# Moving the scores ahead of a bound matmul, the second pv ahead of the scores, and the q transfers to another queue, in a two-layer Perceiver kernel

## The chip, the cores and the metric

The kernel runs on one core of a Trainium2 chip. The metric is device time in microseconds (us), the time of one execution; lower is better. TensorE (PE) does matmuls, VectorE (DVE) and ScalarE (ACT) elementwise work and reductions, GpSimd (POOL) some elementwise work, SyncE (SP) issues most transfers. PSUM, into which TensorE writes, has eight banks of 512 fp32 columns.

## The reference

Two layers work on 128 tokens of width 256. Layer 0 is cross attention over a context of 12544 rows of width 192 (16 heads of 16), a state space block, and attention with eight experts. Layer 1 is cross attention over the same context, a linear attention and a routed feed-forward part. Only the two cross attentions touch the change:

```python
q = (layernorm(x) @ Wq + bq)                 # 128 x 256, 16 heads
k, v = ctx @ Wk + bk, ctx @ Wv + bv          # 12544 x 256 each
s = einsum(q, k) * scale                     # per head 128 x 12544
out = softmax(s) @ v                         # per head
x = x + out @ Wo + bo
```

## The kernel before, in words

The context is taken in 14 chunks of 896 rows (`NCH`, `CK`). For each chunk TensorE projects the keys and the values in fp32, and for each of 16 heads and each half of a chunk it makes one **bound** matmul of 448 columns ("b"), whose row maxima VectorE takes with one reduction; these give a running maximum for each token and head ("m"), which is transposed ("row") and sent by a small transfer into one more row of q. q and k are split into three bf16 parts and stacked on 96 partitions, in six slots of 16: the q stack `qst` is made by six transfers out of `qparts` (after the semaphore `q_split`), the K stack `kst` by twelve transfers a chunk out of `kparts` (function `stack`).

A chunk has seven tiles of 128 rows and two halves of eight heads: 14 **units**. A unit is a **score** step "s" (eight bf16 matmuls of 128 columns into two banks of `st`), "e" (ScalarE takes two exponentials of 128x512 into `pbuf`, one of two halves) and **pv** (eight fp32 matmuls that add value times probability into `ot`). Step pv of a unit waits for its exponentials, the exponentials of unit n wait for pv of unit n - 2, whose half of `pbuf` they overwrite. At a chunk's end ScalarE copies `ot` ("ot"), TensorE transposes it ("o") and VectorE adds it to the total in two operations.

The order of all these steps is written out by hand in `schedule()`, and every engine walks the same list (ScalarE with the first "row" two steps earlier). Each engine executes its own steps strictly in that order. The list is a prologue up to the first score, and then for each chunk c seven **pairs** w = 0 to 6: two pv steps, two scores for the units after next, and between and behind them bound matmuls of the next chunks and single key ("k") or value ("v") projection steps. In a steady pair the order is pv, pv, b, s, b, s, b, b, then k k b (w = 3, 5) or v v b (w = 0, 2), o (w = 1) or the next row (w = 4). w = 6 ends in b b. From chunk 12 on (`single`) the two pv steps are apart: pv, b, s, pv, b, s, b, b, b; and where no bounds are left, pv, s, pv, s.

Bounds, rows, values, keys and o share three PSUM banks in turn (`RING = 3`, assigned by `banks_of`); a step on the ring waits until the step three places before it has been read out. In the prologue keys and values use the four banks of `st` instead, until the first "row" step. Line 584 of the profile is the helper through which most matmuls go, so they are told apart by their tiles: `ring<-arena,qst` is a bound, `st<-qst,arena` a score, `ot<-work,arena` pv, `ring<-warena,wkv` a key projection, `ring<-wkv,warena` a value projection. In the plan "k1" and "k2" are ScalarE's casts of the keys' first and second bf16 parts, and `some(n, c)` takes the next n bounds up to chunk c. The trace counts two records for each fp32 matmul. L1318 is VectorE's reduction, L1054 ScalarE's exponential, L1060 its copy of `ot`, L1019 its read-out of keys, L407 SP's transfers, L564 the q transfers of POOL. `keep_clock(n)` issues n square fp32 matmuls that are never used; `WARM[0]` is their number at the start of the first attention.

## Time and profile before

| | |
|---|---|
| median of 3 runs | 1217.7 us (1211.67 to 1218.07) |
| profiled execution | 1217.7 us, of which the span from the first to the last instruction is 1215.8 |
| mean granted TensorE clock | 0.972 of 2.4 GHz |
| first attention, about | 4 to 500 us |
| second attention, about | 655 to 1135 us |

A row of the order of time reads: start and duration in us, engine, line, operation, tile written and tiles read, shape, number of merged instructions, and in brackets the idle time of the engine just before and what ended it. A matmul's duration holds the time of its way through the array; matmuls overlap, so the time that one takes from the next is the distance of their starts. A row of the stretches reads: stretch and its length, busy us (and instructions) of PE, PEld (weight loads), DVE, ACT and POOL, the mean granted clock as a share of 2.4 GHz, the busy share of the DMA engines, and GB/s.

### The profile page before, as it was taken

Reading aid. Unit: us, or ns where it says so; the run is one execution under the profiler, and the core shown is the slowest. Engines: PE = TensorE matmul, PEld = TensorE weight load, DVE = VectorE, ACT = ScalarE, POOL = GpSimd, SP = SyncE. Lnnn points to the kernel's source line nnn. Section 1 sums busy time; section 2 is a strip of 40 time slices with the busy share of each in tenths; the row PEclk is TensorE's granted clock in tenths of the full one; section 3 lists DMA queues with packets and bytes.
Section 4 is the critical chain, followed back from the end, with each engine's and each line's share of the span. In section 5 each row is a group of like instructions: output and inputs, shape, how many; then the busy total and the mean of one; then the engine's idle time right before and its main releaser. Section 6 shows DMA issues by size and latency. Waiting matters only on the chain.

```text
span 1215.8 us, 30429 instructions
## 1 busy us (share of the span) xinstructions
PE 1113.9 (92%) x12991; PEld 732.4 (60%) x12991; DVE 720.4 (59%) x1356; ACT 707.4 (58%) x1387; POOL 208.8 (17%) x126
## 2 busy tenths in 40 slices
PE   7899999999999999716799999999999999999777
PEld 4456666666666656616697456666566666666565
DVE  3776666666665664588323676656665666674343
ACT  4476666676766658352213466667676676677321
POOL 1231221222221200000001332222222211210000
PEclk9999999999999989858999999999999999999889
DMA  9764444554443360530832954444443444350540
GB/s 207 159 161 120 111 104 119 123 123 97 117 106 102 78 180 3 187 126 1 309 98 56 203 139 106 123 123 113 102 114 102 100 123 120 80 152 3 215 158 5
DMA packets 82904, 144.92 MB, mean 119 GB/s; under 512 B 10056, under 2 KB 72400, under 8 KB 82256
## 3 DMA queue, kind: packets, MB, share of 16 engines
q1 hardware_dynamic: 81488, 142.06, 44.4%
q8 instruction: 103, 1.69, 0.6%
q0 software_dynamic: 384, 0.79, 0.4%
q14 instruction: 33, 0.27, 0.1%
q10 hardware_dynamic: 896, 0.12, 0.1%
HBM read 64.64 MB, written 0.15 MB: 53 GB/s over the span
## 4 chain that ended last, share of the span: by engine, by line
PE 64%; DVE 17%; ACT 11%; issue 4%; DMA 3%; SPq 1%; ACTq 0%; DVEq 0%
PE ring L584 35%; PE st L584 16%; PE ot L584 12%; DVE mpart L1318 7%; ACT work L1054 5%; DVE arena L1457 1%; ACT arena L1019 1%; ACT arena L1030 1%; ACT work L1060 1%; DVE work L1342 1%; DMA warena<-ctxT 1%; SPq L407 1%; DVE work L1338 1%; DMA qst<-rowb 1%; DMA arena<-rows 1%
## 5 line engine op out<-in xcount | busy, mean ns | idle before, releaser
L1318 DVE TENSOR_REDUCE mpart<-ring 128x1 f32<-128x448 f32 x896 | 529.9, 621 | 306.1 <-PE ring L584 301.6
L1054 ACT ACTIVATE work<-st 128x512 f32<-128x512 f32 x784 | 407.1, 603 | 97.3 <-PE st L584 96.5
L584 PE MATMUL ring<-arena,qst 96*128 96x448 bf16 x896 | 284.8, 358 | 4.6 <-DVE mpart L1318 3.9
L584 PE MATMUL st<-qst,arena 97*128 97x128 bf16 x3136 | 241.5, 220 | 4.2 <-DMA qst<-rowb 3.0
L584 PE MATMUL ot<-work,arena 128*17 128x128 f32 x6272 | 235.4, 276 | 7.4 <-issue 0.8
L584 PEld LDWEIGHTS st<-qst,arena 97*128 97x128 bf16 x3136 | 206.9, 98 | 45.6 <-ACT work L1054 6.3
L541 POOL TENSOR_TENSOR arena<-arena 128x896 f32<-128x896 f32 x52 | 98.1, 1886 | 563.6 <-ACT arena L1026 563.4
L584 PEld LDWEIGHTS ot<-work,arena 128*17 128x17 f32 x6272 | 143.7, 97 | 81.0 <-ACT work L1054 37.9
L584 PEld LDWEIGHTS ring<-arena,qst 96*128 96x128 bf16 x896 | 79.9, 98 | 112.8 <-issue 73.2
L584 PE MATMUL ring<-wkv,warena 128*128 128x256 f32 (+1 forms) x616 | 124.9, 400 | 2.4
L584 PE MATMUL ring<-warena,wkv 64*128 64x448 f32 (+1 forms) x352 | 119.8, 576 | 0.6 <-DVE mpart L1318 0.6
L548 POOL TENSOR_TENSOR arena<-arena 128x896 bf16<-128x896 f32 x52 | 98.2, 1888 | 61.8 <-ACT arena L1030 59.8
L584 PEld LDWEIGHTS ring<-wkv,warena 128*128 128x128 f32 (+1 forms) x616 | 84.9, 187 | 39.2 <-DVE mpart L1318 16.8
L1037 ACT COPY arena<-ring 128x512 f32<-128x512 f32 x88 | 42.6, 536 | 87.5 <-PE ring L584 87.5
L1019 ACT ACTIVATE arena<-ring,cols_sb 128x448 f32<-128x448 f32 x88 | 51.0, 631 | 67.0 <-PE ring L584 67.0
L584 PEld LDWEIGHTS ring<-warena,wkv 64*128 64x128 f32 (+1 forms) x352 | 42.9, 186 | 60.1 <-DVE mpart L1318 29.8
L1026 ACT CAST arena<-arena 128x896 bf16<-128x896 f32 x56 | 53.9, 968 | 1.0 <-DMA arena<-arena 0.9
L1030 ACT CAST arena<-arena 128x896 bf16<-128x896 f32 x56 | 52.9, 945 | 2.6 <-DVE arena L1303 2.6
L1338 DVE TENSOR_TENSOR work<-work,alpha 128x512 f32<-128x512 f32 x28 | 19.1, 684 | 42.0 <-PE ring L751 42.0
L560 POOL MEMSET work<- 48x448 f32 x2 | 0.9, 466 | 226.4 <-DVE small L1526 226.1
L584 PE MATMUL st<-arena,consts_sb 128*128 128x128 f32 x64 | 11.1, 354 | 31.1 <-DVE arena L1461 31.1
L584 PE MATMUL st<-warena,wkv 128*128 128x448 f32 (+1 forms) x96 | 32.8, 571 | 3.4 <-DMA wkv<-L_wkv 1.9
(285 smaller groups left out, 774.3 us busy)
## 6 DMA issues: line engine op xcount, KB each, us to landing
arena<-arena SPq DMA_DIRECT2D x336, 224.0 KB, 3.8
arena<-ffn_W SPq DMA_DIRECT2D x16, 1024.0 KB, 13.1
warena<-ctxT SPq DMA_DIRECT2D x60, 224.0 KB, 4.7
warena<-ctxT SPq DMA_DIRECT2D x26, 448.0 KB, 3.9
arena<-f SPq DMA_DIRECT2D x2, 4096.0 KB, 25.0
arena<-scratch_bc SPq DMA_DIRECT2D x1, 2048.0 KB, 6.7
arena<-rows SPq DMA_DIRECT2D x1, 1792.0 KB, 7.1
wkv<-L_wkv SPq DMA_DIRECT2D x8, 128.0 KB, 5.7
```

The costliest lines, as they stand in the source:

```text
L407: sp.dma_start(dst, src).then_inc(sem(name), 16)
L541: nc.gpsimd.tensor_tensor(ktf[:, m * CK:(m + 1) * CK], ktf[:, m * CK:(m + 1) * CK], kparts[:, 0, m * CK:(m + 1) * CK], ALU.subtract).then_ ...
L548: nc.gpsimd.tensor_tensor(kparts[:, 2, m * CK:(m + 1) * CK], ktf[:, m * CK:(m + 1) * CK], kparts[:, 1, m * CK:(m + 1) * CK], ALU.subtract) ...
L584: return nc.tensor.matmul(o, l, r, start=start, stop=stop, **kw)
L1019: nc.scalar.activation(ktf[:, m * CK + hf * HALF:m * CK + (hf + 1) * HALF], SPOT[BANKS[step][0]][:, 0:HALF], ACT.Identity, bias=bk[:, m:m + 1]
L1026: nc.scalar.copy(kparts[:, 0, n * CK:(n + 1) * CK], ktf[:, n * CK:(n + 1) * CK]).then_inc(*signal(f"{lay}_k1_done"))
L1030: nc.scalar.copy(kparts[:, 1, n * CK:(n + 1) * CK], ktf[:, n * CK:(n + 1) * CK]).then_inc(*signal(f"{lay}_k2_done"))
L1037: nc.scalar.copy(vv[:, c % VBUFS, 2 * n:2 * n + tiles, :, 0:HD], SPOT[BANKS[step][0]][:, 0:tiles * D].rearrange("p (t h d) -> p t h d", t= ...
L1054: nc.scalar.activation(pbuf[:, n % 2, half * 512:(half + 1) * 512], st[:, 2 * (n % 2) + half], ACT.Exp).then_inc(*signal(f"{lay}_exp_done"))
L1060: nc.scalar.copy(ots[:, :], ot[:, :]).then_inc(*signal(f"{lay}_ot_out"))
L1318: V.reduce_max(mpart[:, 2 * h + hf:2 * h + hf + 1], ring[:, BANKS[step][0], 0:HALF], AX_X).then_inc(*signal(f"{lay}_b_max"))
L1338: V.tensor_tensor(oacc[:, :, :], oacc[:, :, :], alpha[:, c % 2].rearrange("p (h o) -> p h o", o=1).broadcast_to([P, H, VW]), ALU.mult).the ...
```

## The change

It has four parts. The first attention starts with 16 unused square matmuls instead of 6. The prologue's bound matmuls come in groups of four and two instead of threes, eight come in a row ahead of the last value steps, and the first row step moves ahead of the last two value steps. In the main loop the first bound of each pair moves behind the first score, and the two pv steps are never apart. The six q transfers are issued by SP, ahead of the first K stack, instead of by POOL.

```diff
-WARM = (6, 2)
+WARM = (16, 2)
...
-    plan += pair("v", 0, 0) + pair("v", 0, 2) + pair("k", 1, 0) + pair("k", 1, 2) + [("k1", 1, 0)]
-    plan += some(3, 0) + [("v", 1, 0), ("k1", 1, 1)] + some(3, 0) + [("v", 1, 1), ("k2", 1, 0)]
-    plan += some(3, 0) + [("v", 1, 2)] + some(3, 0) + [("v", 1, 3), ("k2", 1, 1)]
-    for kind, k in (("k", 0), ("k", 2), ("v", 0)):
-        plan += some(3, 0) + [(kind, 2, k)] + some(3, 0) + [(kind, 2, k + 1)]
-    plan += some(2, 0) + pair("v", 2, 2) + [("row", 0, 0)]
-    plan += some(4, 1) + score(0) + some(1, 1) + score(1) + some(2, 1)
+    plan += pair("v", 0, 0) + pair("v", 0, 2) + pair("k", 1, 0) + pair("k", 1, 2) + [("k1", 1, 0)] + some(4, 0)
+    plan += [("v", 1, 0), ("k1", 1, 1)] + some(2, 0) + [("v", 1, 1), ("k2", 1, 0)] + some(4, 0)
+    plan += [("v", 1, 2)] + some(2, 0) + [("v", 1, 3), ("k2", 1, 1)] + some(4, 0)
+    plan += [("k", 2, 0)] + some(2, 0) + [("k", 2, 1)] + some(4, 0)
+    plan += [("k", 2, 2)] + some(2, 0) + [("k", 2, 3)] + some(8, 0)
+    plan += pair("v", 2, 0) + [("row", 0, 0)] + pair("v", 2, 2) + some(2, 1) + score(0) + some(2, 1) + score(1)
+    plan += some(3, 1)
...
-            sums = [("pv", c, 2 * w), ("pv", c, 2 * w + 1)] + [("ot", c, 0)] * (w == UNITS // 2 - 1)
-            single = c >= NCH - 2
-            plan += sums[:1] if single else sums
+            plan += [("pv", c, 2 * w), ("pv", c, 2 * w + 1)]
+            if w == UNITS // 2 - 1:
+                plan.append(("ot", c, 0))
...
-            plan += some(1, limit) + score(c * UNITS + 2 * w + 2) + (sums[1:] if single else [])
-            plan += some(1, limit) + score(c * UNITS + 2 * w + 3)
-            plan += some(n - 2 - made, limit)
+            plan += score(c * UNITS + 2 * w + 2) + some(1, limit) + score(c * UNITS + 2 * w + 3)
+            plan += some(n - 1 - made, limit)
...
+                sp.wait_ge(*done_of(f"{lay}_q_split"))
+                for s, part in enumerate(Q_SPLIT):
+                    load(qst[s:SLOTS * HD:SLOTS, 0].rearrange("l (h m) t -> l h (m t)", m=KC),
+                         qparts[:, part].rearrange("p m t -> p (m t)"), f"{lay}_qst_in")
...
-                pool.wait_ge(*done_of(f"{lay}_q_split"))
-                for s, part in enumerate(Q_SPLIT):
-                    pool.dma_start(qst[s:SLOTS * HD:SLOTS, 0].rearrange("l (h m) t -> l h (m t)", m=KC),
-                                   qparts[:, part].rearrange("p m t -> p (m t)")).then_inc(sem(f"{lay}_qst_in"), 16)
```

## Rows read from the trace of the kernel before

**Rows 1.** The page: busy time by engine, and the costliest group (mean ns of one).
```profile
PE 1113.9 (92%) x12991; PEld 732.4 (60%) x12991; DVE 720.4 (59%) x1356; ACT 707.4 (58%) x1387; POOL 208.8 (17%) x126
...
L1318 DVE TENSOR_REDUCE mpart<-ring 128x1 f32<-128x448 f32 x896 | 529.9, 621 | 306.1 <-PE ring L584 301.6
```

**Rows 2.** Busy time of each engine in three stretches, granted clock, DMA share, GB/s.
```profile
176.80:210.00 33.20, 32.90 (x419) 20.18 (x417) 20.85 (x39) 22.56 (x44) 7.55 (x4) 1.00 0.46 113
448.00:455.00 7.00, 6.63 (x64) 4.18 (x65) 2.41 (x4) 3.26 (x6) 0.00 (x0) 0.52 0.01 4
1107.80:1129.30 21.50, 20.95 (x439) 14.49 (x437) 2.27 (x7) 19.92 (x39) 0.00 (x0) 1.00 0.01 3
```

**Rows 3.** Order of time, a steady pair: start, us, engine, line, tiles, [idle before].
```profile
177.82 1.29 PE L584 MATMUL ot<-work,arena 128*17 128x128 f32 x32
...
179.03 0.36 PE L584 MATMUL ring<-arena,qst 96*128 96x448 bf16 x1
...
179.23 0.61 PE L584 MATMUL st<-qst,arena 97*128 97x128 bf16 x8
...
179.44 2.44 DVE L1318 TENSOR_REDUCE mpart<-ring 128x1 f32<-128x448 f32 x4 [0.71 <-PE ring L584]
...
179.68 0.35 PE L584 MATMUL ring<-arena,qst 96*128 96x448 bf16 x1
...
180.32 0.54 PE L584 MATMUL ring<-arena,qst 96*128 96x448 bf16 x2
...
180.75 2.72 PE L584 MATMUL ring<-warena,wkv 128*128 128x448 f32 x8
```

**Rows 4.** Waits of 176.8 to 210: in total, times, longest.
```profile
PEld ring L584 <- DVE mpart L1318: 2.1, 6, 0.4
```

**Rows 5.** Order of time, from w = 6 to w = 0.
```profile
183.53 1.16 ACT L1019 ACTIVATE arena<-ring,cols_sb 128x448 f32<-128x448 f32 x2 [1.20 <-PE ring L584]
...
185.40 0.60 ACT L1060 COPY work<-ot 128x512 f32<-128x512 f32 x1
...
185.88 2.08 ACT L1054 ACTIVATE work<-st 128x512 f32<-128x512 f32 x4
...
186.64 1.78 PE L584 MATMUL ot<-work,arena 128*17 128x128 f32 x32
...
188.36 0.36 PE L584 MATMUL ring<-arena,qst 96*128 96x448 bf16 x1
...
189.04 2.06 ACT L1054 ACTIVATE work<-st 128x512 f32<-128x512 f32 x4 [0.26 <-PE st L584]
```

**Rows 6.** Order of time, w = 2.
```profile
198.44 2.21 DVE L1318 TENSOR_REDUCE mpart<-ring 128x1 f32<-128x448 f32 x4
...
199.64 2.62 PE L584 MATMUL ring<-wkv,warena 128*128 128x256 f32 x12
```

**Rows 7.** Order of time, a pair of chunk 0.
```profile
65.13 1.07 PE L584 MATMUL ot<-work,arena 128*17 128x128 f32 x32
...
66.13 0.36 PE L584 MATMUL ring<-arena,qst 96*128 96x448 bf16 x1
...
68.49 0.36 PE L584 MATMUL ring<-arena,qst 96*128 96x448 bf16 x1 [0.28 <-DVE mpart L1318]
```

**Rows 8.** Order of time, the last eight units of the second attention.
```profile
1120.40 8.88 ACT L1054 ACTIVATE work<-st 128x512 f32<-128x512 f32 x16 [0.47 <-PE st L584]
```

**Rows 9.** Order of time, both prologues.
```profile
3.94 2.93 PE L584 MATMUL ot<-consts_sb 128*128 128x128 f32 x12 [3.94 <-DMA cols_sb<-cols]
...
11.56 4.62 PE L584 MATMUL st<-warena,wkv 128*128 128x448 f32 x14 [1.89 <-DMA wkv<-L_wkv]
...
38.31 0.99 PE L584 MATMUL st<-warena,wkv 128*128 128x448 f32 x2 [1.24 <-DMA warena<-ctxT]
...
660.77 10.22 SPq L407 DMA_DIRECT2D arena<-arena  x12
...
662.45 3.14 POOL L564 DMA_DIRECT2D qst<-qparts  x6 [5.17 <-DVE qparts L1299]
```

## The prediction

> **What bounds the kernel now.** The page comes first, with the share of busy time of each engine and the groups of its fifth part [rows 1]: TensorE is busy for 92% of the span, VectorE for 59%, ScalarE for 58%. The reader is to see that nothing but TensorE is near its limit on average, and that VectorE's work is 896 reductions of 128x448, one for each bound matmul. Next comes the table by stretches [rows 2]. A steady chunk of the attention takes 33.2 us, TensorE is busy for 32.9 of them at a granted clock of 1.00, and nearly all of the kernel is 28 such chunks. The last stretch of an attention, with no bound matmuls left, has ScalarE busy for 19.9 of 21.5 us and DMA nearly idle: there ScalarE's exponentials set the pace. In the order of time [rows 3] one pair of units in a steady chunk reads so: two pv steps, bound b1, score, b2, score, b3 and b4, then the key matmuls. TensorE takes its steps strictly in the plan's order, so a step that waits stops everything behind it.
>
> **The main loop: one bound matmul moves behind the next score.** Instructions, bytes and sizes stay as they are; 28 chunks keep their 32 bound matmuls each. Before, a pair is pv pv b1 s b2 s b3 b4 X; after, pv pv s b1 s b2 b3 b4 X, where X is the next step on the ring of three PSUM banks (key, value, row or o). X takes b2's bank, so it can't start before b2 is reduced.
> - Counted from b1 at 179.03 [rows 3]: its reduction starts 0.41 later, b2 is issued at 0.65, b3 at 1.29, X at 1.72. A reduction lasts 0.62 [rows 1]. b2's therefore ends at 0.65 + 0.41 + 0.62 = 1.68, and X starts 0.04 behind it. The stream itself (a bound is about 0.20, a score 0.45) would reach X at 1.74. The two coincide. That the release was close is seen in the waits [rows 4]: in this chunk six weight loads of that line waited 0.35 each on average for a reduction.
> - After, b1 stands one score (0.45) later behind the pv pair. b2 is still 0.65 behind b1, but b3 and b4 follow at once and reach X at about 1.25. X still can't start before 1.72. The stream has lost its cover and X is 0.45 later than before, in every pair that has an X.
> - Nothing on TensorE gives it back except waits on ScalarE in the next pv pair, which the earlier score shortens. A bare pv pair lasts 1.00 (65.13 to 66.13) [rows 7]. The one at 177.82 took 1.21 [rows 3]: 0.20 comes back there.
> - By pairs w of the plan: w = 0, 3 and 5 lose 0.45 each, 1.35. w = 4 loses 0.45 - 0.20 = 0.25. w = 1 ends in o, whose two VectorE operations hold up the reductions of w = 2 until 198.44; the value step waits for the second of them until 199.64 [rows 6]. Moving this chain by hand, o is 0.45 later, about 0.1 of pv wait goes, and the reductions of w = 2 end 0.33 later again: 0.66 for the two. w = 6 has no X and the next pv pair waits for ScalarE.
> - That last wait stays. ScalarE evacuates keys from 183.53 (and casts), copies ot at 185.40 and has exponentials from 185.88 to 187.96 [rows 5] without a gap. Its chain starts at the key matmuls' end, which the scores' place doesn't move, so the pv pair from 186.64 to 188.36 ends as late as before behind it. Gain 0.
>
> Sum: 1.35 + 0.25 + 0.66 = 2.26 us a chunk. Chunks 1 to 10 of both attentions: 20 x 2.26 = 45.2. Chunk 11 has the same pairs, with one bound more in w = 3, so that the small operations that end a chunk on VectorE hold back w = 4 already; I take 0.2 off, 2.05, twice: 4.1. In chunk 0 five to seven bounds share a pair, and the sixth comes 2.36 behind the first (66.13 to 68.49) [rows 7], as three reductions must be over; it becomes 0.45 - 0.11 = 0.35 later in four pairs, and w = 4 and 5 add 0.7: 2.1, twice, 4.2. Bounds of this term: 4 pairs of 0.45 with nothing for o and row, 36, and six full ones, 54, for chunks 1 to 10.
>
> **The end: pv no longer alternates with scores.** From chunk 12 on, pv s pv s becomes pv pv s s. In the last nine pairs ScalarE is the bound: 16 exponentials in 8.88 [rows 8], 0.555 each, 2.22 a pair. After, the last exponential of a pair must be followed by the end of pv, a score, and only then the next exponential. The first step took 0.40 (exponentials end 187.96, next step 188.36), the second 0.48 (score 0.20 behind 188.36, exponential at 189.04) [rows 5]: ScalarE idles 0.88. Four exponentials back to back take 2.08 [rows 5]: a pair is 2.96. 18 units are nine pairs of four exponentials, 9 x 2.06 to 2.2 and eight gaps of 0.88 (a little more behind the ot copy and the row): 26 to 27 against 21.5 [rows 2], +4.4 to +5.7, taken as 5.0, twice: 10. In chunk 12's first four pairs bounds fill the gap: +0.6, twice, 1.2. Bounds: nothing if pv's last part is hidden, and 0.88 x 20 = 18.
>
> TensorE then idles for a third of each pair. The rows: in the last stretch, where it hardly pauses, the granted clock is 1.00, 2.4 GHz; at 448 to 455 in the first attention it is 0.52, nearly the lower level [rows 2]. I keep full clock, as its pauses here are below 1.1 us each. The Trainium skill's "TensorE: Matmul & The Clock Gate", section "A second HAM failure mode: psum-queue depth-cycling", reports a kernel in which short, frequent pauses between groups of matmuls made the clock swing. Neither row here shows that for pauses this short; by the rule the end would be dearer, which is a rival below.
>
> **The prologue.** (1) Ten more warm-up matmuls in the first attention. Six took 2.93 us, 0.49 each, [rows 9], so 2.5 (half that time each) to 4.9 later; the keys' first tails waited 1.89 for weights at 11.56, which hides most. At 38.31 TensorE still waited 1.24 for the context of chunk 2, so DMA sets that point: +1.0, bounds 0 and 4. (2) The six q transfers leave POOL's queue for SP's, ahead of the K stack. POOL issued them in 3.14 at 662.45 and nothing there waited for it. SP began its stack at 660.77 and will now wait for the split of q (662.4) and issue six transfers first, so the stack starts nearly 5 us later in the second attention; the first bound there and two later context loads stand behind it. I take +0.6, bounds 0 and 4, for DMA has slack before the first bound there. POOL's gain is worth nothing. (3) Bounds in fours and twos beside chunk 1's and 2's projections: the fourth waits for the first reduction, +0.6 over four groups. Eight in a row are paced by VectorE, 0.53 each (4 in 2.21) [rows 6], about 1.8 longer than the stream; but row 0 goes out before two value steps, whose 2.5 us cover its transfer. They meet: +0.1, then +0.4 at the first pv pair. Prologues together: +3.5, bounds -2 and +9.
>
> **Sum.** 45.2 + 4.1 + 4.2 + 10 + 1.2 + 3.5 = 68. The profiled execution took 1217.7 (span 1215.8), which is also the median of the three runs. Forecast 1217.7 + 68 = 1286 us, +5.6%. Its own range is 1265 to 1303.
>
> **Rivals.**
> - *Earlier scores pay.* The waits of pv for ScalarE go: 0.72 in the pair at 186.64 (1.72 instead of 1.00), 0.20 and about 0.1, 1.04 a chunk, for 24 chunks 25 us: 1193. It decides if ScalarE can start w = 6's exponentials earlier. Against it: ScalarE has no gap from 183.53 on [rows 5]. Chance 0.05.
> - *Nothing moves:* VectorE idles enough for the stall to vanish and the end stays hidden, 1218. Within 0.5% (6 us) is about what a measurement can tell from no change. Against it: X coincides with its release already [rows 3, 4]. 0.04.
> - *Only the ends pay:* X isn't held by b2, and 3.5 + 10 + 2 remain, 1234. 0.10.
> - *Stalls and ScalarE's waits overlap:* the 1.04 a chunk goes as X gets later, 1217.7 + 68 - 25 = 1261. Against it: ScalarE's chain starts behind X. 0.10.
> - *The clock falls in the last stretch.* TensorE's 1.9 a pair (1.00 + 2 x 0.45) becomes 3.8 at 1.2 GHz, 0.86 above 2.96, for 18 pairs 15 us: 1301. It decides if pauses of 1 us in 3 are enough. The page named above speaks for it. 0.12.
> - The forecast: 0.59.
>
> **How the numbers follow.** Faster 0.05, same 0.04 + 0.01 for a sum that happens to cancel, slower 0.90. The range 1255 to 1306 holds the forecast, the overlap and the clock, 0.81; it leaves out the three others.
>
> **What would show it.** A steady chunk of about 35.5 us instead of 33.2; in each, X still 1.72 behind b1, and b1 1.45 behind the start of pv instead of 1.0; TensorE's waits for the reduction up by some 0.4 in each of six pairs; the pv pair after w = 6 as long as before. At the end, ScalarE gaps of about 0.9 after every fourth exponential and 26 us instead of 21.5. In the second attention, the first K transfer at 665 to 666. The prediction is wrong if chunks stay at 33.2, if X comes less than 1.72 behind b1, or if the clock falls to 0.5 in stretches.

## The result and the profile after

The changed kernel takes 1280.9 us (median of 4 runs, 1278.75 to 1282.37) against 1216.4 for the kernel before in the same comparison (4 runs, 1211.67 to 1218.07): ratio 1.0535, 95% interval 1.0501 to 1.0571, slower. The profiled execution has a span of 1282.0 us against 1215.8, 66.2 more. The line numbers have moved by one or two: L583 is the helper, L1317 the reduction, L1053 the exponential, L1018 the read-out of keys, L1059 the copy of `ot`, L711 the row, L750 o, L406 SP's transfers.

The page of the kernel after, its parts 1, 4 (the chain of work that ended last) and 5:

```profile
PE 1140.0 (89%) x13011; PEld 735.0 (57%) x13011; DVE 712.5 (56%) x1356; ACT 704.9 (55%) x1387; POOL 202.1 (16%) x114
...
PE 57%; DVE 24%; ACT 10%; issue 5%; DMA 2%; SPq 2%; DVEq 0%; ACTq 0%
...
L1317 DVE TENSOR_REDUCE mpart<-ring 128x1 f32<-128x448 f32 x896 | 518.8, 620 | 370.0 <-PE ring L583 364.2
```

Part 4 of the page of the kernel before:

```profile
PE 64%; DVE 17%; ACT 11%; issue 4%; DMA 3%; SPq 1%; ACTq 0%; DVEq 0%
```

VectorE's busy time hardly moves [rows 1], and its share of the span falls. Yet its share of the chain that ended last goes from 17% to 24%, and the reduction's own from 7% to 16%. An engine can enter the chain while it does less: what counts is that TensorE now stands still until it is done.

The stretches of the kernel after (columns as in [rows 2]): a steady chunk and the last stretch of the second attention, which answer to the first and third of [rows 2]:

```profile
182.80:218.29 35.49, 33.64 (x418) 20.41 (x418) 20.59 (x39) 22.60 (x44) 7.53 (x4) 1.00 0.43 105
...
1170.60:1196.40 25.80, 23.26 (x425) 12.97 (x426) 2.06 (x7) 19.00 (x39) 0.00 (x0) 1.00 0.01 2
```

From one row step to the next a steady chunk takes 35.49 us, in every chunk of both attentions, against 33.27 before. Measured alike, from the last row step to the end of the last copy of `ot`, the end of an attention takes 26.36 instead of 21.46. The granted clock is 1.00 in both stretches.

The order of time of the kernel after, the same pair as [rows 3]:

```profile
189.09 1.07 PE L583 MATMUL ot<-work,arena 128*17 128x128 f32 x32
...
190.09 0.62 PE L583 MATMUL st<-qst,arena 97*128 97x128 bf16 x8
...
190.55 0.35 PE L583 MATMUL ring<-arena,qst 96*128 96x448 bf16 x1
...
190.74 0.61 PE L583 MATMUL st<-qst,arena 97*128 97x128 bf16 x8
...
190.94 2.33 DVE L1317 TENSOR_REDUCE mpart<-ring 128x1 f32<-128x448 f32 x4 [1.05 <-PE ring L583]
...
191.19 0.80 PE L583 MATMUL ring<-arena,qst 96*128 96x448 bf16 x3
...
192.26 2.72 PE L583 MATMUL ring<-warena,wkv 128*128 128x448 f32 x8 [0.28 <-DVE mpart L1317]
```

b1 stands 1.46 behind the start of pv, where it stood 1.21 behind it [rows 3]: 0.45 later by the score, 0.21 earlier because this pv pair has lost its wait for ScalarE. The keys come 1.71 behind b1, as before (1.72), but now with a wait of 0.28 for the reduction written at their row. The waits of one steady chunk, 188.88 to 224.37, say the same for the other pairs (total, times, longest; [rows 4] has 2.1, 6, 0.4):

```profile
PEld ring L583 <- DVE mpart L1317: 4.9, 13, 0.5
...
PE ring L583 <- DVE mpart L1317: 1.1, 4, 0.3
```

The four are the key and value steps; the row step (L711) and o (L750) have lines of their own, with a wait of 0.3 each. So TensorE now stands still ahead of each of the six X of a chunk.

From w = 6 to w = 0, as [rows 5]:

```profile
195.03 1.16 ACT L1018 ACTIVATE arena<-ring,cols_sb 128x448 f32<-128x448 f32 x2 [2.08 <-PE ring L583]
...
197.38 2.08 ACT L1053 ACTIVATE work<-st 128x512 f32<-128x512 f32 x4
...
198.15 1.78 PE L583 MATMUL ot<-work,arena 128*17 128x128 f32 x32
...
199.86 0.62 PE L583 MATMUL st<-qst,arena 97*128 97x128 bf16 x8
```

The pv pair takes 1.71 until the next step, as before (1.72): ScalarE's read-out of keys, copy and exponentials follow each other from 195.03 as they did from 183.53.

And the end of the second attention:

```profile
1185.33 1.07 PE L583 MATMUL st<-qst,arena 97*128 97x128 bf16 x16
...
1185.82 2.06 ACT L1053 ACTIVATE work<-st 128x512 f32<-128x512 f32 x4 [0.89 <-PE st L583]
...
1186.47 1.88 PE L583 MATMUL ot<-work,arena 128*17 128x128 f32 x32
...
1188.78 2.07 ACT L1053 ACTIVATE work<-st 128x512 f32<-128x512 f32 x4 [0.89 <-PE st L583]
```

Four exponentials, then 0.89 in which ScalarE waits for a score: a pair is 2.96, at full clock. The 0.89 is idle time of ScalarE; TensorE works in it (the end of pv and a score).

Last the second attention's start, which answers to the fourth and fifth of [rows 9]:

```profile
693.94 3.82 SPq L406 DMA_DIRECT2D qst<-qparts  x6
697.81 8.26 SPq L406 DMA_DIRECT2D arena<-arena  x12
...
707.37 0.74 PE L583 MATMUL ring<-arena,qst 96*128 96x448 bf16 x3 [2.18 <-DMA arena<-arena]
```

The K stack stands behind the q transfers, and the first bound waits 2.18 for it.

**Where the 66.2 us of the span lie**, by distances between the row steps, the last copies of `ot` and the end of each attention: chunks 1 to 10, 2.22 each, 44.4 in both attentions; chunk 0, from 24.95 and 26.37 to 28.31 twice, 5.3; chunk 11, from 31.09 to 32.84, 3.5; chunk 12, from 26.75 to 24.07 in the first attention and from 21.66 to 23.03 in the second, -1.3; the end, from 20.87 to 25.77 twice, 9.8. Together 61.7 (chunk c is taken from its row step to the next chunk's, the end up to the start of the last copy). Outside these, 1.2 lie ahead of the first row step, 4.4 between the end of the first attention and the second's first row step, and -1.3 behind the second.

### The profile page after: what moved, and what is told of

Read it like the earlier page. It is cut to its first block, busy times and chain, and to the rows that moved or that the text cites. A ratio compares the mean times of both kernels' runs of the same rounds, so it can differ in the third digit from the quotient of the medians.

```text
span 1282.0 us, 30469 instructions
## 1 busy us (share of the span) xinstructions
PE 1140.0 (89%) x13011; PEld 735.0 (57%) x13011; DVE 712.5 (56%) x1356; ACT 704.9 (55%) x1387; POOL 202.1 (16%) x114
## 3 DMA queue, kind: packets, MB, share of 16 engines
q8 instruction: 103, 1.69, 0.6%
## 4 chain that ended last, share of the span: by engine, by line
PE 57%; DVE 24%; ACT 10%; issue 5%; DMA 2%; SPq 2%; DVEq 0%; ACTq 0%
PE ring L583 28%; DVE mpart L1317 16%; PE st L583 13%; PE ot L583 12%; ACT work L1053 6%; SPq L406 2%; DVE arena L1456 1%; PE ring L750 1%; ACT arena L1018 1%; DMA warena<-ctxT 1%; ACT arena L1029 1%; ACT work L1059 1%; DMA arena<-rows 1%; PE ring L711 1%; DVE arena L1436 1%
## 5 line engine op out<-in xcount | busy, mean ns | idle before, releaser
L1317 DVE TENSOR_REDUCE mpart<-ring 128x1 f32<-128x448 f32 x896 | 518.8, 620 | 370.0 <-PE ring L583 364.2
L1053 ACT ACTIVATE work<-st 128x512 f32<-128x512 f32 x784 | 404.6, 606 | 100.6 <-PE st L583 99.2
L583 PE MATMUL ring<-arena,qst 96*128 96x448 bf16 x896 | 267.4, 357 | 14.9 <-DVE mpart L1317 11.1
L583 PE MATMUL ot<-work,arena 128*17 128x128 f32 x6272 | 232.1, 275 | 9.4 <-ACT work L1053 0.6
L583 PE MATMUL st<-qst,arena 97*128 97x128 bf16 x3136 | 238.2, 219 | 1.1 <-DMA qst<-rowb 1.1
L583 PEld LDWEIGHTS st<-qst,arena 97*128 97x128 bf16 x3136 | 190.8, 98 | 59.3 <-issue 41.0
L583 PEld LDWEIGHTS ot<-work,arena 128*17 128x17 f32 x6272 | 144.6, 97 | 79.4 <-ACT work L1053 46.1
L583 PEld LDWEIGHTS ring<-arena,qst 96*128 96x128 bf16 x896 | 79.1, 98 | 140.8 <-DVE mpart L1317 88.2
L583 PE MATMUL ring<-wkv,warena 64*128 64x256 f32 (+1 forms) x640 | 130.0, 400 | 12.1 <-DVE mpart L1317 12.1
L583 PE MATMUL ring<-warena,wkv 64*128 64x448 f32 (+1 forms) x352 | 119.8, 576 | 11.9 <-DVE mpart L1317 11.9
L583 PEld LDWEIGHTS ring<-wkv,warena 64*128 64x128 f32 (+1 forms) x640 | 88.4, 187 | 47.3 <-DVE mpart L1317 24.0
L1018 ACT ACTIVATE arena<-ring,cols_sb 128x448 f32<-128x448 f32 x88 | 50.9, 630 | 100.3 <-PE ring L583 100.3
L583 PEld LDWEIGHTS ring<-warena,wkv 64*128 64x128 f32 (+1 forms) x352 | 42.9, 186 | 69.0 <-DVE mpart L1317 34.0
L583 PE MATMUL st<-arena,consts_sb 128*128 128x128 f32 x64 | 11.2, 355 | 30.6 <-DVE arena L1460 30.6
L583 PE MATMUL ot<-consts_sb 128*128 128x128 f32 x218 | 31.3, 299 | 3.9 <-DMA cols_sb<-cols 3.9
```

The costliest lines, as they stand in the source:

```text
L583: return nc.tensor.matmul(o, l, r, start=start, stop=stop, **kw)
L1018: nc.scalar.activation(ktf[:, m * CK + hf * HALF:m * CK + (hf + 1) * HALF], SPOT[BANKS[step][0]][:, 0:HALF], ACT.Identity, bias=bk[:, m:m + 1]
L1053: nc.scalar.activation(pbuf[:, n % 2, half * 512:(half + 1) * 512], st[:, 2 * (n % 2) + half], ACT.Exp).then_inc(*signal(f"{lay}_exp_done"))
L1317: V.reduce_max(mpart[:, 2 * h + hf:2 * h + hf + 1], ring[:, BANKS[step][0], 0:HALF], AX_X).then_inc(*signal(f"{lay}_b_max"))
```

## The experiments

The parts alone come first, then the mechanism, then the other direction. Each kernel is compared with the kernel before, timed beside it on the same chip. Ratios stand with their 95% interval; they can differ in the last digits from the quotient of the medians. Each kernel was profiled once.

**1. The main loop's order alone**, in chunks 0 to 11; all else is the kernel before.

```diff
-            plan += some(1, limit) + score(c * UNITS + 2 * w + 2) + (sums[1:] if single else [])
+            plan += (some(1, limit) if single else []) + score(c * UNITS + 2 * w + 2) + (sums[1:] if single else [])
             plan += some(1, limit) + score(c * UNITS + 2 * w + 3)
-            plan += some(n - 2 - made, limit)
+            plan += some(n - 1 - single - made, limit)
```

> The kernel before with the main-loop order alone: the first bound matmul of each pair behind the first score, in chunks 0 to 11 of both attentions; prologue, queues and the end as before. Theory 1, the next ring step is held by the reduction of b2: a steady chunk 35.5 us instead of 33.27 (2.22 more), with X 1.72 behind b1 in every pair; chunk 0 about 2 more; in all 22 x 2.2 + 4 = 52 us, ratio 1.043, 1268. Theory 2, the slower chunk needs the new prologue or the new place of the q transfers (another state of the banks or of the transfers at the loop's start): chunk below 34, ratio below 1.02. Theory 3, the stream itself is slower when three bounds follow each other: the same time as theory 1, but X without a wait for the reduction ahead of it.

1267.5 us, ratio 1.0405 [1.0373, 1.0436], against 1217.5. Its steady chunk is 35.49, that of the whole change to the hundredth. b1 and the keys of a pair w = 5:

```profile
188.89 0.35 PE L584 MATMUL ring<-arena,qst 96*128 96x448 bf16 x1
...
190.60 2.72 PE L584 MATMUL ring<-warena,wkv 128*128 128x448 f32 x8 [0.28 <-DVE mpart L1318]
```

The keys come 1.71 behind b1, after a wait of 0.28 for the reduction. That is theory 1; theory 2 needed a chunk below 34, and theory 3 keys without that wait. Moving one bound behind one score, with nothing added, is three quarters of the loss.

**2. The end alone:** the two pv steps are never apart.

```diff
-            single = c >= NCH - 2
+            single = False
```

> The kernel before with pv steps never apart (the flag single false), all else as before. Theory 1, ScalarE idles 0.88 us between the last exponential of a pair and the next: pairs of 2.96 instead of 2.22, about 5 us at the end of each attention and 0.5 in chunk 12's first four pairs; 10 to 12 us in all, ratio 1.009, 1228. Rival, the clock falls with the pauses: granted clock of 0.5 in the last stretches and 20 us or more, ratio 1.016. Rival, the end is hidden by the first attention's wait for the row transfer: that attention gains nothing and the sum is 5.

1226.7 us, ratio 1.0065 [1.0046, 1.0084]. From the last row step to the last copy of `ot` it takes 25.8 in both attentions instead of 20.87, with the same 0.89 in front of every four exponentials. The ratio makes 8 us (5.6 to 10.2), so twice 4.9 is inside the interval. In this trace chunk 12 of the first attention is 2.7 shorter (24.02), as in the kernel after. In the kernel before, that chunk has a stretch at a granted clock of 0.52 [rows 2] and, at 448.37, a wait of 2.10 for the transfer of the row. The wait isn't what the new end takes away: this kernel waits 2.39 for the same transfer, at 453.3, and has no low clock in the chunk.

The length of this chunk goes with the clock in all the traces. With some 7 us at the lower clock it takes 26.7 to 27.5 (the kernel before, kernels 1, 7, 11, 12), with about half of that 24.4 to 25.5 (3, 4, 8), with none 23.4 to 24.5 (the kernel after, 2, 5, 6, 9, 10). Kernels 5, 9 and 10 have the old end and no low clock there, so it doesn't take the new end to be rid of it.

**3. The prologue's order alone.** The six lines of the plan ahead of the loop are those of the kernel after.

```diff
-    plan += some(3, 0) + [("v", 1, 0), ("k1", 1, 1)] + some(3, 0) + [("v", 1, 1), ("k2", 1, 0)]
...
+    plan += [("v", 1, 0), ("k1", 1, 1)] + some(2, 0) + [("v", 1, 1), ("k2", 1, 0)] + some(4, 0)
...
+    plan += pair("v", 2, 0) + [("row", 0, 0)] + pair("v", 2, 2) + some(2, 1) + score(0) + some(2, 1) + score(1)
+    plan += some(3, 1)
```

> The kernel before with the prologue's plan alone: bounds in fours and twos, eight in a row, the row step ahead of two value steps. Theory 1, the waits of the fourth bound and of the eight: first score 0.5 to 1 later behind the first bound in each attention, chunk 0 unchanged, 2 to 3 us in all, ratio 1.002. Theory 2, the pauses between the eight bounds also drop TensorE's clock in the first attention as the changed kernel's trace shows at 50 us: value steps of chunk 2 there take 4.5 instead of 2.9 us, 1.6 more, 4 us in all. Rival: the row step's earlier place wins more than the eight cost, ratio below 1.

1217.2 us, ratio 1.0005 [0.9987, 1.0023] (10 runs): no change that can be told, though theory 1's 1.002 is inside the interval too. Theory 2's lower clock isn't in the trace, which has full clock up to 449 us. The trace does show moves that nearly cancel in the first attention: its first row step is at 51.57 instead of 52.86, and its chunk 0 takes 26.49 instead of 24.95. In the second, the way from the first bound to the first row step is 25.03 instead of 23.80, as in the kernel after (25.05).

**4. The warm-up matmuls alone.**

```diff
-WARM = (6, 2)
+WARM = (16, 2)
```

> The kernel before with 16 instead of 6 unused matmuls at the start. Theory 1: the transposes come about 3 us later (9.8 instead of 6.7), the 1.9 us of waiting for weights hides most, the first bound comes 0 to 0.5 later as the transfers set it, and the whole is the same within 0.5 us, ratio 1.000. Rival: the delay of 0.7 us of the key projections lives on to the end, ratio 1.0006. Neither can be told from the time; the trace tells by the first bound (28.02 before, 28.5 in the changed kernel) and the first score (55.3 before).

1215.0 us, ratio 0.9982 [0.9965, 0.9999] (10 runs): if anything a gain of 2 us. In the kernel before TensorE waits 1.89 for the keys' weights, until 11.56 [rows 9]; here the key matmuls run from 11.88 with no wait, and the first bound comes at 28.14 instead of 28.02. So the ten matmuls lie for the most part in a wait that is there anyway. Nothing at the start comes earlier; in the profiled execution the gain is the 1.9 us by which chunk 12 of the first attention is shorter, with less low clock (kernel 2).

**5. The q transfers alone:** they leave POOL's queue for SP's, as in the change.

```diff
+                sp.wait_ge(*done_of(f"{lay}_q_split"))
+                for s, part in enumerate(Q_SPLIT):
+                    load(qst[s:SLOTS * HD:SLOTS, 0].rearrange("l (h m) t -> l h (m t)", m=KC),
+                         qparts[:, part].rearrange("p m t -> p (m t)"), f"{lay}_qst_in")
...
-                pool.wait_ge(*done_of(f"{lay}_q_split"))
```

> The kernel before with the six q transfers issued by SP ahead of the first K stack, all else as before. Theory 1, the K stack is late in the second attention: the first bound there waits about 2.2 us for the stack, as it does in the changed kernel (2.18), and nothing gets it back, 2 us in all or 3 with the first attention, ratio 1.002. Rival, it also makes the later context loads late and TensorE waits again before the first score: 4 us and more. Rival, DMA was the limit there anyway: 0.

1217.9 us, ratio 1.0013 [0.9995, 1.0031]. SP's queue and the first bound in its trace:

```profile
662.85 3.83 SPq L407 DMA_DIRECT2D qst<-qparts  x6
666.73 7.71 SPq L407 DMA_DIRECT2D arena<-arena  x12
...
675.12 0.74 PE L584 MATMUL ring<-arena,qst 96*128 96x448 bf16 x3 [1.01 <-DMA arena<-arena]
```

The stack starts at 666.73, 5.96 later than at 660.77 [rows 9]; in the kernel after it starts at 697.81, which is 666.97 when the 30.84 by which the first attention ended later are taken off. The forecast had 665 to 666. It costs the first bound a wait of 1.01 here (expected 2.2), less than a measurement of the whole can tell.

**6. Both halves of the order, without the rest:** the loop of the kernel after, ahead of it the kernel before. The edits are those of 1 and 2 together.

> The kernel before with the whole main loop of the kernel after: its order in chunks 0 to 11 and pv pv s s in chunks 12 and 13. Alone, the order cost 50 us (1267.5) and the end 8 (1226.7, ratio 1.0065). If the two only add, 1275. If they act together in chunk 12, where bounds lie behind an order that has none of its own cover left, each last stretch is 1 to 1.5 dearer, 1278, and chunk 12 to 13 shows it. The remaining 3 to 6 us up to 1281 are then the prologue's and the queue's together. If it comes out at 1281, these two cost nothing in company either.

1281.8 us (6 runs, 1277.78 to 1287.10), ratio 1.0546 [1.0520, 1.0572]. That is as much as the whole change costs; by the two ratios prologue, warm-up and queue add -1 us, with some 5 us either way. It is also more than its halves (1.0405 and 1.0065 make 1.047). One us of the excess has a place: chunk 12 of the second attention takes 23.03, as in the kernel after, where the loop alone has 22.01 and the end alone 21.48, before 21.66. Another 4.4 lie where no edit is, from the end of the first attention to the first row step of the second: 201.9 against 197.47. The stretches show why, first this kernel, then the kernel before, from the end of the first attention to the first bound of the second:

```profile
529.00:707.10 178.10, 134.94 (x833) 116.50 (x832) 95.59 (x164) 51.82 (x142) 4.21 (x8) 0.85 0.43 138
```

```profile
499.70:673.40 173.70, 127.94 (x833) 110.83 (x833) 95.58 (x164) 51.82 (x142) 4.23 (x8) 0.89 0.44 142
```

The same 833 matmuls at a lower mean clock. In the other kernels with this code the stretch is 173.7 (kernels 1, 4, 9 and 12) to 177.6 (kernel 10), and it goes with the time at the lower clock: 37 to 40 us of it in the kernel before and in those four, 51 to 54 in kernels 6, 10 and 11. Kernel 12 holds the edits of kernel 10 and is 3.9 shorter here. That speaks against an effect of the edits; with one profile of each kernel it isn't shown. The kernel after has 176.9 there at 0.89, 3.2 more than before, of which 2.18 are the wait for the K stack.

**7. and 8. Short reductions**, in the kernel before and in the kernel after. Each reduction reads 64 of the 448 columns, and the exponentials are taken of zero times the score, so that neither kernel computes the attention. An exponential lasts 603 ns on average in the kernel before with and without this edit.

```diff
-ring[:, BANKS[step][0], 0:HALF], AX_X
+ring[:, BANKS[step][0], 0:64], AX_X
...
-ACT.Exp)
+ACT.Exp, scale=0.0)
```

> The kernel before with each of the 896 reductions taken over the first 64 of 448 columns, and the exponentials of zero times the score so that they stay finite: part of the maxima and the scores' values are left out, all instructions and their order stay. Theory 1 (the ring step is held by the reduction of b2, and before it was covered by the stream): steady chunk 33.2 as before, 0.1 or 0.2 less where o or a row waited; chunk 0 some 2 us shorter. Theory 3 (the stream sets it): the same. It is the base for the next kernel.

> The changed kernel with the same short reductions (first 64 of 448 columns, exponentials of zero times the score). Theory 1, the release by the reduction is what costs: X follows the last bound at once, and a steady chunk falls from 35.49 to the 33.0 to 33.2 of the kernel before with short reductions. Theory 3, the stream of three bounds behind a score is slower in itself (weight loads not covered): the chunk stays at 35.3 to 35.5. In between, half and half. The ends keep their 2.96 a pair in either.

1192.8 us for before (2 runs, 1191.06 and 1194.50; ratio 0.9810 [0.9765, 0.9856]) and 1216.3 for after (8 runs, 1213.54 to 1221.38; ratio to the kernel before 1.0004 [0.9984, 1.0025]). The change costs 23.5 us with short reductions and 65 with whole ones. About 10 of the 23.5 are the two ends (26.56 instead of 21.55 each), the rest lies mainly in the chunks. The pair of w = 5 in each, first before, then after, both with short reductions:

```profile
207.89 0.36 PE L584 MATMUL ring<-arena,qst 96*128 96x448 bf16 x1
...
209.56 2.62 PE L584 MATMUL ring<-warena,wkv 128*128 128x448 f32 x8
```

```profile
210.69 0.35 PE L583 MATMUL ring<-arena,qst 96*128 96x448 bf16 x1
210.88 0.61 PE L583 MATMUL st<-qst,arena 97*128 97x128 bf16 x8
211.33 0.73 PE L583 MATMUL ring<-arena,qst 96*128 96x448 bf16 x3
212.00 2.72 PE L583 MATMUL ring<-warena,wkv 128*128 128x448 f32 x8
```

A short reduction takes 0.225. The release is then at 0.65 + 0.41 + 0.23 + 0.04 = 1.33 behind b1, and in the kernel after the keys come at 1.31 instead of 1.71. In the kernel before they come at 1.67, by the stream alone. So 0.05 lie between the stream (1.67) and the release with whole reductions (1.72 in [rows 3]), where the prediction had the stream at 1.74. The steady chunk of after is 33.09 instead of 35.49, that of before 32.30 in the second attention (32.30 and 32.53 in turn in the first) instead of 33.27. So the change costs 0.7 to 0.8 a chunk instead of 2.22. I had expected 33.2 for the kernel before, and that missed by 0.9: its chunk too held waits for reductions, 0.05 in front of each X and the rest in the steps behind it.

The two lengths give VectorE's price per column: (620 - 225) / (448 - 64) = 1.03 ns. The Trainium skill's "VectorE: DVE Perf Modes", section "The perf-mode tier table (the rule you actually need)", lists `tensor_reduce` in the 1x mode alone. Its section "Side-by-side: where the cycles go for N=2048 bf16" gives that mode one element a cycle, which at the page's 0.96 GHz makes an estimated 1.04 ns a column; the runs agree with 1.03.

**9. The dose doubled:** every bound of a pair behind both scores, in chunks 0 to 11.

```diff
-            plan += some(1, limit) + score(c * UNITS + 2 * w + 2) + (sums[1:] if single else [])
-            plan += some(1, limit) + score(c * UNITS + 2 * w + 3)
-            plan += some(n - 2 - made, limit)
+            plan += (some(1, limit) + score(c * UNITS + 2 * w + 2) + sums[1:] if single
+                     else score(c * UNITS + 2 * w + 2) + score(c * UNITS + 2 * w + 3))
+            plan += some(1, limit) + (score(c * UNITS + 2 * w + 3) if single else [])
+            plan += some(n - 2 + (not single) - made, limit)
```

> The kernel before with every bound matmul of a pair behind both scores in chunks 0 to 11: pv pv s s b1 b2 b3 b4 X. Forecast's theory (X waits for the reduction of b2's bank): b1 stands 0.90 behind its old place; b2 is now 0.20 behind b1 and is reduced behind it, so X comes 0.41 + 0.62 + 0.62 + 0.04 = 1.69 behind b1, 0.87 later than before. w = 0, 3, 5 lose 0.87 each, w = 4 0.67, w = 1 and 2 together 1.1: 4.4 a chunk, 37.7 in the steady state, and 1217 + 24 x 4.4 = about 1320. Rival (the cost of the change belongs to the score that stands right behind pv, whatever the bounds do behind it): 35.5 a chunk as in the kernel with one bound behind, 1268. Rival (VectorE catches up when its reductions come in one row): between 35.5 and 36.5.

1315.7 us (4 runs, 1315.24 to 1316.75), ratio 1.0825 [1.0809, 1.0841], 4 below the forecast of the release theory and far from the other two. The steady chunk is 37.51 (forecast 37.7). Its pair of w = 5:

```profile
194.40 1.07 PE L585 MATMUL ot<-work,arena 128*17 128x128 f32 x32
195.40 1.07 PE L585 MATMUL st<-qst,arena 97*128 97x128 bf16 x16
196.30 0.73 PE L585 MATMUL ring<-arena,qst 96*128 96x448 bf16 x3
197.37 0.36 PE L585 MATMUL ring<-arena,qst 96*128 96x448 bf16 x1 [0.34 <-DVE mpart L1319]
197.90 2.73 PE L585 MATMUL ring<-warena,wkv 128*128 128x448 f32 x8 [0.17 <-DVE mpart L1319]
```

b4 waits for b1's bank until 1.07 behind b1 (0.41 + 0.62 + 0.04), and the keys for b2's until 1.60; the forecast's 1.69 took 0.62 for the second reduction, and one that follows another at once ends only 0.53 behind it (1.60 - 1.07). From the start of pv to the keys it is 3.50, against 3.17 in the kernel after.

**10. The opposite:** the bounds earlier, pv b1 pv b2 s s b3 b4 X, in chunks 0 to 11.

```diff
-            plan += sums[:1] if single else sums
+            plan += sums[:1] + some(1, c + 1 if w < 4 else c + 2) + ([] if single else sums[1:])
...
-            plan += some(1, limit) + score(c * UNITS + 2 * w + 2) + (sums[1:] if single else [])
-            plan += some(1, limit) + score(c * UNITS + 2 * w + 3)
+            plan += (some(1, limit) if not single else []) + score(c * UNITS + 2 * w + 2) + (sums[1:] if single else [])
+            plan += (some(1, limit) if single else []) + score(c * UNITS + 2 * w + 3)
```

> The kernel before with the bounds earlier in chunks 0 to 11: pv b1 pv b2 s s b3 b4 X. X takes b2's bank, and b2 now stands two scores ahead of b3: counted from b2 the stream reaches X at 0.20 + 0.90 + 0.40 = 1.50, the release is at 0.41 + 0.62 + 0.04 = 1.07. Forecast's theory: the stream sets every X, the waits of the weight loads for a reduction nearly go, and what they and the chain behind o cost comes back: a chunk 32.6 to 33.0 instead of 33.27, 1203 to 1212. Rival (before, the release cost nothing any more, and only being later costs): 33.2, 1217. Rival (a bound between the two pv steps costs more than it frees, as the exponentials come later for it): 33.4 or more, 1220 and up.

1218.7 us (12 runs), ratio 1.0018 [1.0003, 1.0034]; a steady chunk is 33.39. The gain that I gave the best chance didn't come. The third theory of the expectation has the right chunk (33.4), though not the time (1220 and up), and its reason, later exponentials, isn't what the rows show. The pair of w = 3:

```profile
202.75 0.63 PE L584 MATMUL ot<-work,arena 128*17 128x128 f32 x16
203.32 0.36 PE L584 MATMUL ring<-arena,qst 96*128 96x448 bf16 x1
203.61 0.63 PE L584 MATMUL ot<-work,arena 128*17 128x128 f32 x16
204.17 0.36 PE L584 MATMUL ring<-arena,qst 96*128 96x448 bf16 x1
204.37 1.06 PE L584 MATMUL st<-qst,arena 97*128 97x128 bf16 x16
205.27 0.54 PE L584 MATMUL ring<-arena,qst 96*128 96x448 bf16 x2
205.65 2.66 PE L584 MATMUL ring<-warena,wkv 128*128 128x448 f32 x8
```

The keys come 1.48 behind b2, by the stream (1.50) and with no wait: the release is out of the way. But pv b pv b takes 1.62 (202.75 to 204.37), where its parts in the kernel before make 1.40 (1.00 and twice 0.20): a bound ahead of a pv step takes 0.29 until the next start instead of 0.20, and each half of pv 0.56 or 0.57, where in the kernel before a first half takes 0.45 until the second and the second 0.55 until the bound, 0.50 on average. That eats what was freed. From one pv pair's start to the next, w = 1 to 4 are 0.12, 0.10, 0.12 and 0.18 longer than before, w = 6 is 0.05 longer and w = 5 0.06 shorter. Only w = 0 gains, 0.40: its pv pair waited for ScalarE in the kernel before, and the bounds now fill this wait.

**11. Two bounds moved to the pair that waits anyway.** In w = 6, the pv pair behind the bounds waits for ScalarE [rows 5]; two bounds of w = 5, which end in front of keys, are moved there. The edit reaches chunk 0 too, and it leaves two bounds ahead of the keys of w = 5, not three.

```diff
-        per_pair = ((7, 6, 6, 6, 4) if c == 0 else (5, 4, 5, 5, 4)) + (5, 4)
+        per_pair = ((7, 6, 6, 6, 4) if c == 0 else (5, 4, 5, 5, 4)) + (3, 6)
```

> The kernel before with two bounds moved from pair w = 5 to w = 6 in chunks 1 to 13 (3 and 6 instead of 5 and 4). By theory 1 the pv pair behind w = 6 waits 0.7 us for ScalarE, whose chain runs from the key matmuls, so bounds there cost nothing until they are held by reductions themselves: the fifth comes 1.72, the sixth 2.36 behind the first. In w = 5 the keys then follow b3, with no wait. Chunk 33.27 less 0.4: 32.9, 8 us in all, ratio 0.993. Rival: the sixth bound's wait of 0.4 eats half, 33.1, ratio 0.997. Rival: nothing, as ScalarE's chain starts earlier but ends as late relative to the chunk: 1.000.

1210.7 us (10 runs, 1205.52 to 1214.39), ratio 0.9942 [0.9920, 0.9965], forecast 0.993: the fastest of the kernels with whole reductions, ahead of both before and after. Its w = 6:

```profile
186.32 0.80 PE L584 MATMUL ring<-arena,qst 96*128 96x448 bf16 x3
187.40 0.36 PE L584 MATMUL ring<-arena,qst 96*128 96x448 bf16 x1 [0.28 <-DVE mpart L1318]
187.69 1.07 PE L584 MATMUL ot<-work,arena 128*17 128x128 f32 x32
188.69 0.36 PE L584 MATMUL ring<-arena,qst 96*128 96x448 bf16 x1
```

The pv pair takes 1.00 instead of 1.72: TensorE makes two bounds in the time in which it stood still. A steady chunk is 32.79 instead of 33.27.

**12. Experiments 4, 10 and 11 in one kernel.** The edits are theirs.

> The bounds earlier as in the kernel pv b1 pv b2 s s b3 b4 X, with two bounds moved from w = 5 to w = 6 (1210.7 alone) and 16 warm-up matmuls (1215.0 alone). If the first takes off 4 to 8 us and the parts add, 1200 to 1206. If the two moves of bounds free the same waits, no better than the better of them, about 1208.

1228.2 us (5 runs), ratio 1.0105 [1.0090, 1.0119], slower than the kernel before and than both of my forecasts. A steady chunk is 33.66, 0.27 more than in kernel 10. Its w = 6:

```profile
187.03 0.73 PE L584 MATMUL ring<-arena,qst 96*128 96x448 bf16 x3
188.10 0.36 PE L584 MATMUL ring<-arena,qst 96*128 96x448 bf16 x1 [0.34 <-DVE mpart L1318]
188.40 0.63 PE L584 MATMUL ot<-work,arena 128*17 128x128 f32 x16
188.96 0.36 PE L584 MATMUL ring<-arena,qst 96*128 96x448 bf16 x1
```

With a bound between the pv steps the wait that the two moved bounds were to fill is nearly gone (pv b pv b takes 1.86 in kernel 10 at this place, 0.24 above the bare pair). So moving them there makes w = 6 0.90 longer, of which 0.34 are the sixth bound's wait for its bank, while w = 5 gives back 0.37 and w = 0 0.25. The chunks make some 6 of the 9.5 us between this kernel and kernel 10; in the profiled executions 3.4 more are chunk 12 of the first attention, which has low clock here and none there. Gains read off separate kernels don't add when they use the same idle time.

## Why the prediction was right, and where its terms were off

The forecast was 1286, +68 against the profiled 1217.7; measured 1280.9, a ratio that makes +65 of 1216.4 (61 to 70 by its interval). The mechanism of the main loop and of the end is shown. That the sum came out so close is in part luck: some small terms missed in opposite directions.

- **X waits for b2's reduction.** Confirmed three ways: X stays 1.71 behind b1 in the kernel after; with reductions of 0.225 it comes at 1.31 (computed 1.33), and the cost of the change falls from 65 to 23.5 us; with the bounds one more score later the chunk is 37.51. The rival that nothing moves and the one that only the ends pay fall with the first. One reading was a little off: the stream alone reaches X at 1.67, not 1.74, so that in the kernel before the release already held each X by 0.05, and with short reductions that kernel gains 0.9 a chunk. TensorE's wait ahead of each X is 0.28, where 0.4 was forecast; the loss is 0.45 all the same.
- **2.26 a chunk, by pairs.** Measured 2.22. From one pv pair's start to the next, w = 5 is 6.12 against 5.88, w = 6 2.94 against 2.94, w = 0 7.16 against 6.72, w = 1 3.76 against 3.31, w = 2 6.02 against 5.82, w = 3 6.11 against 5.67, w = 4 3.38 against 2.93: +0.24, 0, +0.44, +0.45, +0.20, +0.44, +0.45. The forecast had 0.66 for w = 1 and 2 (0.65 measured), 0.45 for w = 0 and 3 each, nothing for w = 6, and 0.70 for w = 4 and 5 together (0.69). It booked the 0.20 that comes back in w = 4; the wait that goes is that of the pv pair of w = 5.
- **w = 6 gives nothing.** Confirmed: 1.71 against 1.72. With it fall the rival of earlier scores that pay and that of overlapping waits: ScalarE's chain hangs on the key matmuls. Its read-out starts 2.8 behind them and 4.83 ahead of the end of the pv pair, in the kernel before as in the kernel after. Kernel 11 shows that this wait can be used, by bounds and not by scores.
- **Chunks 0 and 11.** Forecast 4.2 and 4.1, measured 5.3 and 3.5. Of the 5.3, kernel 1 has 3.7, 1.8 in each attention (forecast 2.1 each). The rest is 1.6 in the first attention, and kernel 3 has it there with the prologue's order alone; the sum had no term of this size for it.
- **The end.** Idle 0.88 for ScalarE forecast, 0.89 measured; pair 2.96 both; 5.0 each forecast, 4.9 measured. Chunk 12 was the weakest step: +0.6 each forecast, +1.4 and -2.7 measured. It was computed for bounds that fill the gap, and the bounds there wait for their banks as well once the loop's order has changed (kernel 6); the -2.7 goes with the low clock that the kernel before has in this chunk and the kernel after has not. Kernels with the old end come with and without it (kernel 2 above), so the -2.7 may be luck of the two profiles; that it is no effect of the change isn't shown, and what puts the low clock there is open.
- **The prologue.** Forecast +3.5. Alone its three parts have ratios of 1.0005, 0.9982 and 1.0013; their effects add to nothing, with nearly 4 us either way, and kernel 6 has the whole loss without them. So the runs can tell this term neither from nothing nor from the forecast. Its steps are visible in the trace: the stack is 6 us later, not 5, and the first bound of the second attention waits 2.18 for it, where I took 0.6; from there to the first row step it is 1.25 longer, as in kernel 3. The ten warm-up matmuls, taken at +1.0, cost nothing.
- **The clock.** In the last stretch TensorE is granted 1.00 throughout; the same 1.00 stands in the steady chunk. The rival of 1301 falls. But its condition never came about: the prediction let TensorE idle for a third of each pair, in pauses of about 1 us, and the trace has it busy for 23.26 of 25.80 us (2.65 of the 2.96 of the pair from 1185.82). pv follows the exponentials in four parts, which spreads it over ScalarE's work, and leaves gaps of 0.08 ahead of the parts; the longest gap of the stretch is 0.30. What longer pauses would do to the clock isn't shown. The Trainium skill's "TensorE: Matmul & The Clock Gate", section "A second HAM failure mode: psum-queue depth-cycling", reports swings of the clock for a kernel with short, frequent pauses between groups of matmuls; in this trace pauses of up to 0.30 brought none.

Open stays what sets the places and lengths of the low-clock stretches outside the steady chunks; they move single profiles by up to 4.4 us and blur every term of a few us.

## What to carry to other kernels

Where a stream and a release coincide, the stream has no cover left: any step moved ahead of the producer costs its full length, once for each time that the bank comes round, though no engine has more to do. Read it by the distance from the producer to the step that reuses its bank, before and after: if this distance stays while the producer moves, the release binds. And look for the waits that a reordering can't shorten, as that behind w = 6: work moved into them is free once, and only once.

## What the runs showed of the hardware

- A reduction of 448 columns lasts 0.62, but one that follows another at once ends only 0.53 behind it: four in a row take 2.21 [rows 6], and their records overlap. Its cost goes by columns, 1.03 ns each between 64 and 448.
- Changing between fp32 matmuls with 17 columns of weights (pv) and bf16 ones of 128 (bounds) costs TensorE: a bound takes 0.29 until the next start ahead of a pv step and 0.20 otherwise, and a pv half that is cut off from the other 0.56 instead of 0.50 on average. Which of the differences between the two kinds costs this isn't shown.
- Ten square fp32 matmuls more at the kernel's start, ahead of a wait for weights, cost nothing (0.9982 [0.9965, 0.9999]).
- The stretch between the attentions, with the same instructions, took 173.7 us at a mean granted clock of 0.89 in one kernel and 178.1 at 0.85 in another, and TensorE was busy for 127.9 and 134.9 of it: 4.4 us between two profiles, with no edit in that stretch.
